# Reordering the prologue and the side work of the first half turn in a two-layer graph kernel

## The diff under test

In the prologue, the transposes of tiles 10 to 19, and the rounding and subtracting of several tiles, change places with the normalization of half 0 and of the next batch; `h1_relu(0, 3)`, `row_sums(1, 0)` and `add_b0(1, 1)` move behind the prologue into turn 0. In the rounds, h of half 1 moves from positions (0, 2) and (1, 1) to (0, 1) and (0, 3); the first and the last batch get tables of their own for h, z and v. The h0 work of turns 9 and 10 moves into turns 10 and 11, ahead of the exponential on ScalarE and behind the weight product on VectorE; one row sum moves from turn 10 to 9; `output` of the batch before moves behind the low part of the side work of position 3.

The diff:

```diff
--- before.py
+++ after.py
@@ -23,12 +23,19 @@
 SIDE = {(6, 1): ("y", 1, 0), (6, 3): ("y", 1, 1), (8, 1): ("h", 1, 0), (8, 3): ("h", 1, 1),
         (9, 3): ("v", 1, 0), (10, 3): ("v", 1, 1), (11, 2): ("z", 1, 0), (12, 1): ("z", 1, 1),
         (12, 3): ("v", 1, 2), (13, 2): ("v", 1, 3), (14, 1): ("y", 1, 2), (14, 3): ("y", 1, 3),
-        (0, 2): ("h", 0, 2), (1, 1): ("h", 0, 3), (1, 3): ("z", 0, 2), (2, 2): ("z", 0, 3),
+        (0, 1): ("h", 0, 2), (0, 3): ("h", 0, 3), (1, 3): ("z", 0, 2), (2, 2): ("z", 0, 3),
         (3, 1): ("v", 0, 4), (4, 1): ("v", 0, 5), (4, 3): ("v", 0, 6), (5, 2): ("v", 0, 7)}
 
 
-SUMS = {1: [(1, 1)], 3: [(1, 2)], 4: [(1, 3)], 6: [(1, 4), (1, 5)], 8: [(1, 6)], 10: [(1, 7)], 14: [(2, 0)]}
-H0 = {9: (2, 0), 10: (2, 1), 11: (2, 2), 12: (2, 3), 14: (2, 4), 0: (1, 5), 2: (1, 6), 3: (1, 7)}
+FIRST = {(0, 1): None, (0, 3): None, (1, 1): ("h", 0, 2), (1, 3): ("h", 0, 3), (2, 2): ("z", 0, 2),
+         (3, 1): ("z", 0, 3), (3, 3): ("v", 0, 4)}
+LAST = {(1, 3): None, (2, 2): ("z", 0, 2), (3, 1): ("z", 0, 3), (3, 3): ("v", 0, 4)}
+
+
+
+SUMS = {1: [(1, 1)], 3: [(1, 2)], 4: [(1, 3)], 6: [(1, 4), (1, 5)], 8: [(1, 6)], 9: [(1, 7)], 14: [(2, 0)]}
+H0 = {11: (2, 2), 12: (2, 3), 14: (2, 4), 0: (1, 5), 2: (1, 6), 3: (1, 7)}
+H0_AHEAD = {10: (2, 0), 11: (2, 1)}
 XB = {11: (2, 0), 13: (2, 1), 1: (1, 2), 5: (1, 3)}
 X1B = {8: (1, 0), 9: (1, 1), 0: (0, 2), 2: (0, 3)}
 STATS = {3: (0, 2), 4: (2, 4), 8: (4, 6), 10: (6, 8)}
@@ -210,9 +217,11 @@
             return (2 * a + r // QT) % HALVES * QT + r % QT
 
         def side_at(b, t, pos):
-            if (t, pos) not in SIDE:
+            own = FIRST if b == 0 else LAST if b == B - 1 else {}
+            place = own[(t, pos)] if (t, pos) in own else SIDE.get((t, pos))
+            if place is None:
                 return None
-            kind, later, n = SIDE[(t, pos)]
+            kind, later, n = place
             return (kind, b + later, n) if b + later < B else None
 
         def weight_buf(b, t):
@@ -383,24 +392,23 @@
             for n in range(9, 12):
                 adj_lo(n)
             rstd_x1(0, 0)
+            rstd_x1(0, 1)
             adj_lo(12)
-            rstd_x1(0, 1)
             adj_lo(13)
+            adj_lo(14)
             rstd_x(1, 0)
-            adj_lo(14)
+            adj_lo(15)
+            rstd_x(1, 1)
             add_b0(0, 2)
-            adj_lo(15)
             add_b0(0, 3)
-            rstd_x(1, 1)
+            adj_lo(16)
             add_bv(0, 0)
+            adj_lo(17)
             add_bv(0, 1)
-            adj_lo(16)
             add_b0(1, 0)
-            adj_lo(17)
             rstd_x1(0, 2)
+            adj_lo(18)
             rstd_x1(0, 3)
-            adj_lo(18)
-            add_b0(1, 1)
             adj_lo(19)
 
             for b in range(B):
@@ -418,6 +426,8 @@
                         adj_lo(n)
                     if t in (6, 14) and b + 1 < B:
                         rstd_x1(b + 1, 0 if t == 6 else 2)
+                    if b == 0 and t == 0:
+                        add_b0(1, 1)
                     if t in XB and b + XB[t][0] < B:
                         add_b0(b + XB[t][0], XB[t][1])
                     if t in X1B and b + X1B[t][0] < B:
@@ -493,15 +503,15 @@
                 adj_hi(n)
             adj_hi(8)
             adj_hi(9)
+            adj_hi(10)
             g_split(0, 0)
             act.wait_ge(sums_done, 1)
             act.activation(sums[:, :], bank_s[:, :], ACT.Copy).then_inc(sums_ready, 1)
-            adj_hi(10)
             adj_hi(11)
             row_sums(0, 4)
             row_sums(0, 5)
+            adj_hi(12)
             h1_relu(0, 0)
-            adj_hi(12)
             adj_hi(13)
             h1_relu(0, 1)
             adj_hi(14)
@@ -513,29 +523,33 @@
             h0_relu(1, 0)
             side_hi(("z", 0, 0))
             side_hi(("z", 0, 1))
+            adj_hi(16)
             h0_relu(1, 1)
-            adj_hi(16)
             g_split(0, 1)
-            for r in range(QT):
-                side_hi(("v", 0, r))
+            side_hi(("v", 0, 0))
+            side_hi(("v", 0, 1))
             adj_hi(17)
+            side_hi(("v", 0, 2))
+            side_hi(("v", 0, 3))
             h0_relu(1, 2)
             h0_relu(1, 3)
+            h0_relu(1, 4)
+            adj_hi(18)
             h1_relu(0, 2)
-            h1_relu(0, 3)
-            adj_hi(18)
-            h0_relu(1, 4)
-            row_sums(1, 0)
             adj_hi(19)
 
             for b in range(B):
                 for t in range(TILES):
                     side_hi(side_at(b, t - 1, 3))
+                    if t in H0_AHEAD and b + H0_AHEAD[t][0] < B:
+                        h0_relu(b + H0_AHEAD[t][0], H0_AHEAD[t][1])
                     act.wait_ge(s_done, nth(TILES, b, t))
                     if t < KT:
                         act.wait_ge(gk_ready, nth(KT, b, t))
                     act.activation(score_bank(b, t), score_bank(b, t), ACT.Exp,
                                    bias=gk[:, t % KT:t % KT + 1]).then_inc(exp_ready, 1)
+                    if b == 0 and t == 0:
+                        h1_relu(0, 3)
                     if t in (7, 15) and b + 1 < B:
                         h1_relu(b + 1, 0 if t == 7 else 2)
                     side_hi(side_at(b, t, 1))
@@ -548,6 +562,8 @@
                     if n < TILES * B:
                         adj_hi(n)
                     side_hi(side_at(b, t, 2))
+                    if b == 0 and t == 0:
+                        row_sums(1, 0)
                     for later, k in SUMS.get(t, []):
                         if b + later < B:
                             row_sums(b + later, k)
@@ -723,54 +739,54 @@
                 h0_split(0, r)
             h0_split(0, 7)
             split_w()
-            transpose_tile(8)
-            transpose_tile(9)
+            for n in range(8, 12):
+                transpose_tile(n)
             g_rest(0, 0)
-            transpose_tile(10)
-            transpose_tile(11)
+            transpose_tile(12)
+            transpose_tile(13)
             split_products(0)
             invert_sums(0, 0)
+            transpose_tile(14)
+            transpose_tile(15)
             layer0_end(0, 0)
-            transpose_tile(12)
             layer0_end(0, 1)
             split_products(1)
-            transpose_tile(13)
             stats_x(1, 0, 4)
-            transpose_tile(14)
             side_lo(("h", 0, 0))
             side_lo(("h", 0, 1))
-            transpose_tile(15)
             stats_x(1, 4, 8)
+            transpose_tile(16)
+            transpose_tile(17)
             h0_split(1, 0)
             side_lo(("z", 0, 0))
             side_lo(("z", 0, 1))
             h0_split(1, 1)
-            transpose_tile(16)
-            transpose_tile(17)
+            transpose_tile(18)
             g_rest(0, 1)
             for r in range(QT):
                 side_lo(("v", 0, r))
+            h0_split(1, 2)
             invert_sums(0, 1)
-            h0_split(1, 2)
             layer0_end(0, 2)
+            h0_split(1, 3)
             layer0_end(0, 3)
-            h0_split(1, 3)
-            transpose_tile(18)
+            transpose_tile(19)
             h0_split(1, 4)
-            transpose_tile(19)
 
             for b in range(B):
                 for t in range(TILES):
-                    if t == 1 and b > 0:
-                        output(b - 1, 1)
                     if t == (10 if b == B - 1 else 9):
                         output(b, 0)
                     side_lo(side_at(b, t - 1, 3))
+                    if t == 1 and b > 0:
+                        output(b - 1, 1)
                     dve.wait_ge(exp_ready, nth(TILES, b, t))
                     dve.wait_ge(a_t_ready, nth(TILES, b, t))
                     dve.wait_ge(p_lo_ready, nth(TILES, b, t - 2))
                     dve.tensor_tensor(pf[:, t % 2], score_bank(b, t), a_t[:, (TILES * b + t) % RING],
                                       ALU.mult).then_inc(p_ready, 1)
+                    if t in H0_AHEAD and b + H0_AHEAD[t][0] < B:
+                        h0_split(b + H0_AHEAD[t][0], H0_AHEAD[t][1])
                     n = TILES * (b + 1) + t + AHEAD
                     if n < TILES * B:
                         dve.wait_ge(p_ready, nth(TILES, b, t))
```

## The program it belongs to

```python
    h = jnp.maximum(_layernorm(x, axis=-1), 0.0)
    x = x + _L0_gnn_ref(h, adj, L0_gnn_W, L0_gnn_b)      # adj @ (h @ W + b) / row sums of adj
    h = jnp.maximum(_layernorm(x, axis=-1), 0.0)
    x = x + _L1_gnn_ref(h, adj, L1_gnn_Wq_w, L1_gnn_Wq_b, L1_gnn_Wk_w, L1_gnn_Wk_b, L1_gnn_Wv_w, L1_gnn_Wv_b)
    ...
    query = jnp.einsum('bnd,od->bno', x, Wq_w) + Wq_b
    keyt = jnp.einsum('bnd,od->bno', x, Wk_w) + Wk_b
    value = jnp.einsum('bnd,od->bno', x, Wv_w) + Wv_b
    weight = adj * jnp.exp(jnp.einsum('bqd,bkd->bqk', query, keyt))
    weight = weight / jnp.sum(weight, axis=2, keepdims=True)
    return jnp.einsum('bqk,bkd->bqd', weight, value)
```

## Baseline

| | before |
|---|---|
| median of 3 runs, us | 746.45 (745.06 to 747.78) |
| the profiled execution: time, us | 747.71 |
| its span, us | 745.9 |
| TensorE busy, us | 709.6 (95%) |
| VectorE busy, us | 455.2 (61%) |
| ScalarE busy, us | 474.4 (64%) |
| GpSimd busy, us | 462.6 (62%) |
| mean granted clock of TensorE, share of full | 0.991 |

### Its profile

One profiled execution on the slowest core, in us unless ns is written; L12 is line 12 of the kernel. 1 busy time (PEld: TensorE's weight loads), 2 busy tenths in 40 slices (PEclk: granted clock), 3 DMA queues, 4 the chain that ended last, 5 costly groups with the idle time before them and its releaser, 6 DMA issues.

```text
span 745.9 us, 12418 instructions
## 1 busy us (share of the span) xinstructions
PE 709.6 (95%) x4216; PEld 626.7 (84%) x4216; DVE 455.2 (61%) x1125; ACT 474.4 (64%) x858; POOL 462.6 (62%) x423
## 2 busy tenths in 40 slices
PE   2987999999999999999999999999999999999997
PEld 2876898888989888898988989888888989888797
DVE  5577567665676657675676657667567654735332
ACT  5546776667666677666676766757666577745342
POOL 4756766575666657657675666756667565654343
PEclk9989999999999999999999999999999999999999
DMA  9963666354552575515663347534554245200111
GB/s 250 216 146 80 142 142 170 84 113 116 145 137 57 127 166 135 134 33 142 142 170 86 84 108 160 142 74 113 151 147 120 59 115 117 81 5 1 28 29 29
DMA packets 99582, 83.92 MB, mean 113 GB/s; under 512 B 8640, under 2 KB 91840, under 8 KB 99520
## 3 DMA queue, kind: packets, MB, share of 16 engines
q1 hardware_dynamic: 96512, 81.30, 44.8%
q10 hardware_dynamic: 3008, 1.84, 0.9%
HBM read 74.71 MB, written 8.39 MB: 111 GB/s over the span
## 4 chain that ended last, share of the span: by engine, by line
PE 78%; DVE 10%; ACT 6%; issue 4%; DMA 1%; POOL 0%; ACTq 0%; DVEq 0%
PE att L795 7%; PE att L793 7%; PE att L794 7%; PE bank_s L793 6%; PE bank_s L795 6%; PE bank_s L794 6%; PE agg L793 6%; PE agg L794 6%; PE agg L795 6%; PE bank_t L793 6%; PE bank_t L795 5%; PE bank_t L794 5%; DVE a_t L594 2%; DVE pf L772 2%; ACT bank_s L537 1%
## 5 line engine op out<-in xcount | busy, mean ns | idle before, releaser
L412 POOL TENSOR_TENSOR lo<-pf,hi 128x512 fp32r<-128x512 f32 x128 | 165.6, 1294 | 204.8 <-ACT hi L546 204.8
L349 POOL TENSOR_TENSOR lo<-a_t,hi 128x512 fp32r<-128x512 f32 x128 | 165.7, 1295 | 17.2 <-ACT hi L450 16.0
L772 DVE TENSOR_TENSOR pf<-bank_s,a_t 128x512 f32<-128x512 f32 x118 | 81.4, 690 | 105.4 <-ACT bank_s L537 105.1
L793 PE MATMUL att<-v_hi,hi 128*128 128x258 f32 x512 | 144.9, 283 | 0.0
L795 PE MATMUL att<-v_hi,lo 128*128 128x258 f32 x512 | 144.6, 282 | 0.0
L794 PE MATMUL att<-v_lo,hi 128*128 128x256 f32 x512 | 144.3, 282 | 0.0
L537 ACT ACTIVATE bank_s<-bank_s,gk 128x512 f32<-128x512 f32 x118 | 77.9, 660 | 96.8 <-PE bank_s L795 95.8
L546 ACT ACTIVATE hi<-pf 128x512 fp32r<-128x512 f32 x128 | 80.8, 631 | 71.5 <-DVE pf L772 70.8
L793 PE MATMUL agg<-hi,h_hi 128*128 128x512 f32 x256 | 103.9, 406 | 3.6 <-POOL lo L349 3.6
L450 ACT ACTIVATE hi<-a_t 128x512 fp32r<-128x512 f32 x128 | 80.8, 632 | 34.3 <-DVE a_t L594 13.2
L795 PE MATMUL agg<-hi,h_lo 128*128 128x512 f32 x256 | 102.3, 400 | 0.0
(11 more groups left out here) (152 smaller groups left out, 1425.8 us busy)
## 6 DMA issues: line engine op xcount, KB each, us to landing
rows<-in_adj_dram SPq DMA_DIRECT2D x124, 256.0 KB, 4.7
nat<-in_adj_dram SPq DMA_DIRECT2D x240, 128.0 KB, 2.7
xs<-in_x_dram SPq DMA_DIRECT2D x60, 128.0 KB, 4.7
out_dram<-xs SPq DMA_DIRECT2D x60, 128.0 KB, 2.3
rows<-in_adj_dram ACTq DMA_DIRECT2D x4, 256.0 KB, 8.7
xs<-in_x_dram ACTq DMA_DIRECT2D x4, 128.0 KB, 5.0
xs<-in_L_gnn_W_dram SPq DMA_DIRECT2D x1, 256.0 KB, 6.4
xs<-in_L_gnn_Wq_w_dram SPq DMA_DIRECT2D x1, 256.0 KB, 6.0
```

The lines of the kernel that those rows point to most:

```text
L349: pool.tensor_tensor(lo[:, adj_buf(n)], a_t[:, n % RING], hi[:, adj_buf(n)], ALU.subtract).then_inc(a_lo_ready, 1)
L412: pool.tensor_tensor(lo[:, w], pf[:, t % 2], hi[:, w], ALU.subtract).then_inc(p_lo_ready, 1)
L772: dve.tensor_tensor(pf[:, t % 2], score_bank(b, t), a_t[:, (TILES * b + t) % RING], ALU.mult).then_inc(p_ready, 1)
L793: pe.matmul(dst, l_hi, r_hi, start=start, stop=False)
```

## A guess before measuring

TensorE, fixed in order and busy 95% of the span, bounds the kernel. 2.0 + 3.6 + 2.6 - 1.5 + 7.3 + 4.1 - 1.8 = 16.3 us, plus 1.5 for restarts: 746.45 - 17.8, about 729 us, range 723 to 737.

## Timing with the edit

The edit saved 2.8% of the run time.

The changed kernel takes 724.67 us (median of 4, 724.29 to 730.13), the kernel before 746.63 us (median of 4, 745.06 to 747.78). The medians differ by 22.0 us. The ratio is 0.9724 with a 95% interval of 0.9675 to 0.9774: faster by 2.8%.

What follows compares the result with a forecast made beforehand.

Steps and rivals of the forecast that it cites:

- The waits of the prologue: Prologue: two TensorE waits go, 2.0 and 3.6 us, plus 2.6 for the lower clock, less 1.5 given back.
- the wait for h: Prologue: TensorE's 2.0 us wait for the first normalized rows, whose rounding stood behind adjacency work on three engines, goes.
- tile 18: Prologue: TensorE's 3.6 us wait for this tile's low part, its transpose standing behind the end of layer 0, goes.
- the lower clock behind them: Prologue: each of the two stalls is followed by a lower-clock stretch, about 1.3 us each, 2.6 more gained.
- What is given back: End of prologue: tile 19's rounding ahead of the first exponential, behind a long stretch of VectorE, costs 1.5 us.
- The waits of the rounds: Steady turns: half 1's z waits for ht_lo, 7.3 us in seven, and for v_lo, 4.1 in six; both go.
- The reasons given: Steady turns: h one slot earlier, output behind ht_lo and h0 work behind v remove the 7.3 and 4.1 us waits.
- The charge for the tight slot: Turn's start: h right behind the first scores finds its rows barely late; 0.3 us in six turns, 1.8 charged.
- the restarts: Steady turns: restarts behind the vanished waits add perhaps 1.5 us of gain.
- The other side: Turns 10, 11 and turn's start: h0 rounding and h transposes hold TensorE 1 us or more each; about 753 us; slower 0.03.

## Looking back

### Why the prediction was right

Of the pieces named below, y is the aggregate times W, h the transposes of the normalized rows, z the product of the projection matrices with h, and v the values; ht_lo, z_lo and v_lo are low parts that VectorE writes. A batch is 16 turns.

**The main cause.** TensorE, busy 95% of the span, lost its waits. The change does no less work, but of the 23.4 us between the two profiled executions 20 lie where waits of TensorE, or the lower clock behind one, are gone. Three groups carry most of it, and each was put back alone. With the old prologue the kernel took 733.81 us, and lined up with the trace of the changed kernel it lost 7.0 us there. With h of half 1 in its old positions in batches 1 to 6 it took 732.53 us (5.0 us lost in those batches), and with v rounded behind the h0 work and the row sum 735.21 us (5.6 us lost). The losses are those of one traced execution each; the times differ by more, for a later start and stretches at the lower clock that come and go between executions of one kernel. The last batch gained 2.5 us more. The measured time, 724.67 us, lies 4.3 us under the predicted 729 and inside 723 to 737.

**The waits of the prologue: right in sum, by offsetting terms.** The forecast was 2.0 us for the wait for h and 3.6 for tile 18, 2.6 for the lower clock behind them, less 1.5 given back: 6.7 us. The two profiled executions gain 6.57 us between the end of the first y and turn 5 of the first batch. Up to the first z they gain 3.80 of it, where 3.3 had been forecast for the wait for h and the clock behind it. A wait of 0.83 us in front of y of half 1, which the sum left out, gave 0.87. That both stalls would be followed by the lower clock was read from the one profile, and it is luck: with the old prologue put back the same wait for h, 2.23 us, had the full clock behind it, and the time it saved was lost in a longer wait of y, 2.40 us, for VectorE. The two came out at 6.6 and 7.0 us with different pieces. What is given back was undersized. The reason given for it holds for one wait: ScalarE rounds tile 19 from 62.40 us and starts the first exponential at 62.93, though the last matmul of its scores starts at 61.50, and TensorE then waits 0.94 us for VectorE's product of that exponential with the adjacency (`pf`):

```profile
62.40 0.63 ACT L460 ACTIVATE hi<-a_t 128x512 fp32r<-128x512 f32 x1 [0.86 <-DVE a_t L610]
62.93 0.64 ACT L549 ACTIVATE bank_s<-bank_s,gk 128x512 f32<-128x512 f32 x1
```

The second was not foreseen, 2.06 us for ht_lo one turn on, where the kernel before waited 0.51. Together they are 2.5 us more than before, and not 1.5. Both show only while TensorE is not held at tile 18: with that tile alone late again the kernel took 731.98 us, its wait there was 4.45 us, and the two shrank to none and 0.49. Work that TensorE no longer waits for leaves it waiting for the next thing, one turn on.

**The waits of the rounds: right, with one reason wrong.** The waits of z for ht_lo and for v_lo together held 11.4 us, and none of them is left. The reasons given hold for h one slot early and for v ahead of the h0 work. They do not hold for output, which was to help by standing behind ht_lo: with output put back ahead of ht_lo, no wait for ht_lo returned in a round, and the kernel took 726.49 us (723.78 to 729.36), which cannot be told from 724.67. With h in its old positions, six waits of 0.84 us returned though output stayed behind.

**The charge for the tight slot: right.** TensorE now waits for h's rows at the start of a batch, as forecast at 0.3 us. In the changed kernel the last matmul of the scores starts at 150.04 us and would let the next start 0.23 us later, but the transposes begin at 150.47, when the rounding is done, 0.2 us late:

```profile
149.34 1.08 ACT L472 ACTIVATE h<-xs,nmr,rstd 128x256 f32<-128x256 f32 x2
150.04 0.39 PE L811 MATMUL bank_s<-ht_hi,z_lo 128*128 128x512 f32 x1
150.47 0.66 PE L962 MATMUL bank_t<-ident,h 128*128 128x128 f32 x4
```

**What was mis-sized: the restarts.** For the rounds behind turn 5 of the first batch the forecast was 7.3 + 4.1 for the waits, less 1.8 for the tight slot, and 1.5 for the restarts behind them: 11.1 us. 13.37 came. Most of the difference lies in the steady batches: 10.89 us up to turn 5 of batch 6, where the same terms give 8.8. A wait that the trace gives as 0.68 us cost 0.93 when it was put back (5.6 us over six), and the charge of 1.8 was nearer 1.2. The last batch gained 2.48 us: the 2.26 us wait, and behind it seven 512-column matmuls at the lower clock, less 1.02 us of new waits for z_lo. Such matmuls overlap, so the durations of 0.63 and 0.39 us are not what they cost: their starts stand 0.43 us apart at the lower clock and 0.23 at the full one. Seven of them cost 1.4 us by that, an estimate that agrees with the 1.3 us taken for each stretch.

**What no term could hold: luck.** 3.47 us of the difference between the profiled executions lies ahead of any removed wait, and it is probably why the measured time lies under 729. It is a first tile 1.03 us later, and the lower clock among the first matmuls and behind the weight products. Neither is an effect of the order. The five other profiled kernels with the new prologue, or the new one but for tile 18, had their first matmul at 13.34 to 13.88 us, all later than the 13.16 of the kernel before, and the profiled changed kernel had it at 12.13. Four of these six had the matmuls of the first y at the lower clock, and the kernel with the old prologue put back had them at the full clock. Over 14 executions of the kernel before, timed beside the experiments, the mean granted clock of the whole span, which also holds the stretches behind stalls, was 0.990 to 0.995 and never higher; three of the four of the changed kernel had 1.0 and took 724.29 to 724.95 us, the fourth 0.995 and took 730.13.

**The other side was not close.** It needed the h0 work ahead of the exponential in two turns and h at a turn's start to hold TensorE a microsecond each, three such holds in each of six batches. The first held it not at all: the changed kernel has no wait of TensorE in those turns, since ScalarE only filled a wait for the scores. The second held it 0.2 us a batch.

### What to carry to other kernels

When one engine sets the time with a fixed order of work, list its waits one by one, and for each ask which piece of another engine's program stands in front of the piece that it needs: moving that piece by one slot was worth the wait here, with 0.1 to 0.3 us for the restart, and behind a stall of 2 us or more in seven of twelve cases a stretch at half clock too. Count as well what the bounding engine will wait for next once it is no longer held: the two waits that grew here took back 2.5 us. Let another engine do its deferrable work where it waits for the bounding one anyway, and not right before the piece that this one needs next. Test each part of such a bundle alone: here one of the moves (output) brought nothing, and one (the last batch's table) half a microsecond in the trace.

### What the runs showed of the hardware

Whether the lower clock follows a stall of about 2 us differed from one execution to the next. In the eight profiled executions, past the first matmul of each, it came three times behind eight waits of 2.04 to 2.26 us, each time behind the four waits of 2.40 to 4.45 us, and never behind a wait under 1.4 us. Windows of TensorE behind the wait for ht_lo of batch 0 (2.11 and 2.10 us, right before them), of the changed kernel with output put back, and then with the h slots put back:

```profile
77.00:80.00 3.00, 3.00 (x16) 1.00 0.62 171
```

```profile
76.00:80.00 4.00, 4.00 (x15) 0.66 0.75 192
```

The same 2.1 us wait was followed by the full clock (2.4 GHz) in one kernel and by 1.2 GHz in the other, where a 512-column matmul took 0.63 us instead of 0.39. The stretch behind the weight products, whose matmuls have 1 to 256 columns, was likewise followed by the full clock in three of the eight executions and by the lower one in five. At the start of the kernel 8 to 14 matmuls of 512 columns ran at the lower clock before it rose. The Trainium skill, "TensorE: Matmul & The Clock Gate", section "Part 1: The HAM clock gate (the "warmup" mystery)", says that the throttled clock is the default, that activity releases it, and that the number of slow matmuls at the start differs between runs of one kernel because the window of the monitor runs free; these traces agree, with 8 to 14 in eight executions of kernels whose first matmuls are the same. For this kernel it means that the removal of a stall gives back more than the stall in some executions and only the stall in others, and the spread of about 5 us among the times of one kernel goes with the clock: with output put back, two executions at a mean clock of 1.0 took 723.78 and 724.46 us, two at 0.994 took 728.52 and 729.36.
